# Eight result buffers, a full-height second down projection, and GpSimd's additions spread over the expert loop of a retention and mixture-of-experts layer

## What was changed

The diff has five parts.

1. `Y_BUFS` goes from 4 to 8; the four new buffers lie in `early_w`, where the q, k and v weights were. The store stays on SyncE's queue. The eviction of tile t now waits for the store of tile t-8.
2. The second down matmul takes 128 rows. Rows 48 to 127 of `w2_slab` are zeroed: slots 0 to 11 by GpSimd at the start (SyncE waits for it before its first expert load), slots 12 to 15 by VectorE after the k and v projections (SyncE waits for it before loads 12 to 15).
3. The copies of x to `resid` and the zero row move ahead of loads 12 to 15.
4. GpSimd adds the biases at two places of each ring of 16 tiles (k = 4 and 12), and the last two chunks in the last ring. The keys are scaled by ScalarE in the end stage, 16 activations of 3 x 32 columns between the steps of the shared expert, with a constant per head.
5. `sum_parts(0)` moves from the shared expert's loop to the first step of the retention loop, and the other sums move on by up to one step.

```diff
-Y_BUFS = 4
+Y_BUFS = 8
...
-        w2_sb = view(w2_slab, 0, RING, H)[0:F2]
+        w2_sb = view(w2_slab, 0, RING, H)
...
+        y_near = sb("y", [P, 4, H])
+        y_bufs = [y_near[:, b, :] for b in range(4)] + [early_w[:, b * H:(b + 1) * H] for b in range(Y_BUFS - 4)]
...
+            sp.wait_ge(w2_zero, 1)
             for s in range(RING):
                 if s == FIRST_LOADS:
+                    sp.dma_start(resid[0:T, :].rearrange("(c p) h -> p c h", p=P), x_v).then_inc(resid_done, 16)
+                    sp.dma_start(resid[T:RESID_ROWS, :], x[0:P, :]).then_inc(resid_done, 16)
+                    sp.dma_start(routed[TILES * P:(TILES + 1) * P, :], zero[:]).then_inc(zero_row_out, 16)
                     sp.wait_ge(rows_in[1], 16)
-                    sp.wait_ge(kv_ps, NC)
+                    sp.wait_ge(w2_zero, 2)
                 if s >= PACE:
                     sp.wait_ge(w_in[s - PACE], 32)
                 load_expert(s, s)
...
+            nc.gpsimd.memset(w2_slab[:, 0:FIRST_LOADS * H], 0.0).then_inc(w2_zero, 1)
...
             fetch(0, 0)
+            pool.wait_ge(kv_sb, NC)
+            pool.wait_ge(bias_in, 32)
             with pool.Fori(0, E // RING - 1) as i:
                 for k in range(1, RING + 1):
                     fetch(i * RING + k, k)
+                    if k in (4, 12):
+                        bias_kv(i * 2 + (k // 12))
...
-            def scale_k(c):
-                pool.wait_ge(y_ps, E - RING + KS_SLOT + c + 1)
-                G.tensor_tensor(ks[:, c, :], kv[:, c, 0:H], c_32("kscale"), ALU.mult)\
-                    .then_inc(ks_ready, 1)
...
+            def scale_k(h, chunks):
+                nc.scalar.activation(ks[:, chunks, h * D:(h + 1) * D], kv[:, chunks, h * D:(h + 1) * D], ACT.Identity,
+                                     scale=c_32("kscale")[:, h:h + 1]).then_inc(ks_ready, 1)
...
+                if n < 4:
+                    for h in (2 * n, 2 * n + 1):
+                        for first in range(0, NC, SEQ_CHUNKS):
+                            scale_k(h, slice(first, first + SEQ_CHUNKS - 1))
...
             w_low(0, 0)
+            dve.wait_ge(kv_ps, NC)
+            V.memset(w2_slab[:, FIRST_LOADS * H:RING * H], 0.0).then_inc(w2_zero, 1)
...
-            LAST_SUMS = [[(sum_parts, 1)], [(finish, 0), (sum_parts, 2)], [(finish, 1)], [(finish, 2), (sum_parts, 3)],
+            LAST_SUMS = [[(sum_parts, 0)], [(finish, 0), (sum_parts, 1)], [(finish, 1), (sum_parts, 2)], [(finish, 2), (sum_parts, 3)],
...
-                mm(ps[6 + k % 2][:, 0:H], aT[0:F2, k % 2, P:2 * P], w2_sb[0:F2, slot, :],
+                mm(ps[6 + k % 2][:, 0:H], aT[:, k % 2, P:2 * P], w2_sb[:, slot, :],
                    start=False, stop=True).then_inc(y_ps, 1)
```

More of the change, by code:

```diff
@@ L43 @@
 _at = 0
-for _n, _w in (("ident", P), ("mask8", 8), ("padrow", 1), ("iota_e", E), ("slot_e", E), ("slot_x", E), ("iota_s", P), ("gc", NG), ("kscale", H), ("qscale", NG * P), ("decay", HEADS * P)):
+for _n, _w in (("ident", P), ("mask8", 8), ("padrow", 1), ("iota_e", E), ("slot_e", E), ("slot_x", E), ("iota_s", P), ("gc", NG), ("kscale", HEADS), ("qscale", NG * P), ("decay", HEADS * P)):
     C32[_n] = (_at, _at + _w)
@@ L344, in _ @@
                 load_expert(s, s)
-            sp.dma_start(resid[0:T, :].rearrange("(c p) h -> p c h", p=P), x_v).then_inc(resid_done, 16)
-            sp.dma_start(resid[T:RESID_ROWS, :], x[0:P, :]).then_inc(resid_done, 16)
-            sp.dma_start(routed[TILES * P:(TILES + 1) * P, :], zero[:]).then_inc(zero_row_out, 16)
             def store_tile(t, k, row):
@@ L351, in store_tile @@
                 sp.sem_inc(sp_waited, 1)
-                sp.dma_start(row, y[:, k % Y_BUFS, :]).then_inc(y_out[k % Y_BUFS], 16)
+                sp.dma_start(row, y_bufs[k % Y_BUFS]).then_inc(y_out[k % Y_BUFS], 16)
             with sp.Fori(0, E // RING - 1) as i:
@@ L467, in fetch, with bias_kv @@
                 gather(k % AHEAD)
+            def bias_kv(c):
+                part = kv[:, c, :] if isinstance(c, int) else kv[:, bass.ds(c, 1), :].rearrange("p a h -> p (a h)")
+                G.tensor_tensor(part, part, bkv_sb[:], ALU.add).then_inc(kvb_ready, 1)
             fetch(0, 0)
+            pool.wait_ge(kv_sb, NC)
+            pool.wait_ge(bias_in, 32)
             with pool.Fori(0, E // RING - 1) as i:
@@ L484, in _ @@
                     fetch(E - RING + fetched_at(k), fetched_at(k))
[L485 to L495, removed]
+                if k in (2, 4):
+                    bias_kv(NC - 3 + k // 2)
             pool.wait_ge(ov_ready, 1)
@@ L511, in _ @@
                         out=resid, out_offset=bass.IndirectOffsetOnAxis(ap=ov_idx[:, 1:2], axis=0),
-                        in_=y[:, 0, :], in_offset=None, compute_op=ALU.add).then_inc(resid_done, 16)
+                        in_=y_bufs[0], in_offset=None, compute_op=ALU.add).then_inc(resid_done, 16)
             pool.wait_ge(y_ps, n_ov + TILES)
@@ L601, in expert_act @@
                 if not (isinstance(t, int) and t < 2):
-                    evac_y(t - 2, k - 2, isinstance(t, int) and t < 6)
+                    evac_y(t - 2, k - 2, isinstance(t, int) and t < Y_BUFS + 2)
                 if ahead >= 3:
@@ L609, in expert_act @@
                 evac_aT(t, k)
-            for k in range(6):
+            for k in range(Y_BUFS + 2):
                 expert_act(0, k)
             with act_e.Fori(0, E // RING - 1) as i:
-                for k in range(6, RING + 6):
+                for k in range(Y_BUFS + 2, RING + Y_BUFS + 2):
                     expert_act(i, k)
-            for k in range(6, RING + EXTRA):
+            for k in range(Y_BUFS + 2, RING + EXTRA):
                 expert_act(E // RING - 1, k, ahead=min(3, RING + EXTRA - 1 - k))
@@ L636, in _ @@
                     act_e.wait_ge(resid_done, j * 16 + 32)
-                    nc.scalar.copy(y[:, 0, :], ps[6][:, 0:H]).then_inc(y_sb, 1)
+                    nc.scalar.copy(y_bufs[0], ps[6][:, 0:H]).then_inc(y_sb, 1)
             act_e.wait_ge(y_ps, n_ov + TILES)
+            act_e.wait_ge(kvb_ready, NC)
+            act_e.wait_ge(late_in, 32)
             act_e.wait_ge(shared_in, 64)
+            def scale_k(h, chunks):
+                nc.scalar.activation(ks[:, chunks, h * D:(h + 1) * D], kv[:, chunks, h * D:(h + 1) * D], ACT.Identity,
+                                     scale=c_32("kscale")[:, h:h + 1]).then_inc(ks_ready, 1)
             last = FS - 2 * P
@@ L1374, in _ @@
             pe.wait_ge(qs_ready, NG)
-            pe.wait_ge(ks_ready, NC - NC // SEQ_CHUNKS)
+            pe.wait_ge(ks_ready, HEADS * (NC // SEQ_CHUNKS))
             shared_down(0)
```

21 lines of the change are left out of this document (8 added, 13 removed).

## What the kernel has to compute

```
x   = x + retention(xn) + moe(xn)
retention: q, k, v = xn@W + b, 8 heads of 32; causal with a decay g per head,
           chunk by chunk: out = ((q k^T) * D) v + (q * g^(i+1)) S,
           S = g^C * S + (k * g^(C-1-j))^T v
moe:       scores = softmax(xn @ gate^T), 64 experts, the best 6 of each token, weights normed to 1
           routed = sum over 6 experts of comb * (silu(g) * u) @ w_down,  F = 176
           shared = the same with one expert of width 352, no weight
```

## Baseline

| what | value |
|---|---|
| time, median of 3 runs | 311.47 us (310.45 to 313.72) |
| time of the profiled execution | 310.64 us |
| its span, first to last instruction | 308.8 us |
| mean granted TensorE clock | 0.938 of full speed |
| TensorE (PE) busy | 281.8 us, 91% |
| VectorE (DVE) / ScalarE (ACT) / GpSimd (POOL) busy | 193.9 / 165.6 / 157.4 us |
| moved by DMA | 67.36 MB, mean 218 GB/s |

### Its profile

How to read it: one execution, slowest core, us unless ns; L and a number is a source line. 1 busy time by engine, 2 the same in 40 slices (tenths; PEclk the granted TensorE clock), 3 DMA queues, 4 the chain that set the end, 5 groups by cost and what they waited for, 6 DMA issues and landing times.

```text
span 308.8 us, 6264 instructions
## 1 busy us (share of the span) xinstructions
PE 281.8 (91%) x1586; PEld 210.0 (68%) x1586; DVE 193.9 (63%) x475; ACT 165.6 (54%) x451; POOL 157.4 (51%) x145
## 2 busy tenths in 40 slices
PE   8778596999999999999999999969999999999950
PEld 7645474777777777777777777746754548999950
DVE  3669746755555566665655557997725468527781
ACT  1477246677777777777777777644642334204200
POOL 1286537533333333333333337896106887777860
PEclk9999989999999999999999999995999998558995
DMA  6998406999998999999999999940116333343440
GB/s 207 343 371 275 163 21 211 372 345 290 292 293 283 299 289 286 297 282 290 293 293 300 278 316 294 339 167 17 54 68 207 96 92 96 111 119 105 133 122 18
DMA packets 35305, 67.36 MB, mean 218 GB/s; under 512 B 6110, under 2 KB 22650, under 8 KB 35267
## 3 DMA queue, kind: packets, MB, share of 16 engines
q1 hardware_dynamic: 29504, 51.61, 50.9%
q0 software_dynamic: 5776, 15.48, 16.8%
HBM read 58.84 MB, written 12.19 MB: 230 GB/s over the span
## 4 chain that ended last, share of the span: by engine, by line
DMA 43%; POOL 15%; DVE 12%; PE 11%; issue 11%; SPq 5%; POOLq 1%; ACT 1%; DVEq 0%; ACTq 0%
DMA w_slab<-in_w 36%; POOL w_split L454 7%; SPq L359 3%; PE ps L1216 3%; POOL early_w L454 3%; DMA routed<-y 2%; POOL end_of_ring L454 2%; PE ps L1245 2%; POOL digits L454 2%; DVE one_hots L762 2%; DMA digits<-table,gcol 2%; PE ps L1244 2%; DMA x_slab<-in_x 1%; DVE one_hots L772 1%; PE ps L1133 1%
## 5 line engine op out<-in xcount | busy, mean ns | idle before, releaser
L445 POOL DMA_INDIRECT digits<-table,gcol x65 | 67.6, 1039 | 95.7 <-DVE gcol L932 87.3
L1216 PE MATMUL ps<-w_split,xT_both 128*128 128x352 f32 x390 | 81.2, 343 | 4.1 <-DVE xT_both L820 2.7
L1216 PEld LDWEIGHTS ps<-w_split,xT_both 128*128 128x128 f32 x390 | 61.6, 190 | 26.3 <-issue 22.9
L807 DVE SCALAR_TENSOR_TENSOR act_slab<-ps,digits,sg 128x176 f32<-128x176 f32 x64 | 25.6, 400 | 57.7 <-ACT sg L571 53.2
L815 DVE TENSOR_TENSOR w_split<-w_ring,w_split 128x704 fp32r<-128x704 f32 x65 | 58.5, 901 | 1.0 <-ACT w_split L559 0.5
L559 ACT CAST w_split<-w_ring 128x704 fp32r<-128x704 f32 x65 | 50.9, 784 | 0.0
L584 ACT COPY y<-ps 128x256 f32<-128x256 f32 x65 | 24.3, 374 | 44.4 <-PE ps L1245 42.0
L1245 PE MATMUL ps<-w_slab,act_slab 48*128 48x256 f32 x130 | 45.9, 433 | 0.0
L1244 PE MATMUL ps<-w_ring,act_slab 128*128 128x256 f32 x130 | 39.9, 390 | 0.0
L1245 PEld LDWEIGHTS ps<-w_slab,act_slab 48*128 48x128 f32 x130 | 19.4, 187 | 22.2 <-issue 22.2
L454 POOL DMA_INDIRECT w_split<-routed,key_idx x24 | 26.7, 1111 | 7.3 <-issue 7.3
(11 more groups left out here) (177 smaller groups left out, 404.5 us busy)
## 6 DMA issues: line engine op xcount, KB each, us to landing
w_ring<-in_w SPq DMA_DIRECT2D x65, 480.0 KB, 4.0
routed<-y SPq DMA_DIRECT2D x65, 128.0 KB, 4.4
w_slab<-in_w SPq DMA_DIRECT2D x65, 48.0 KB, 4.8
digits<-table,gcol POOLq DMA_INDIRECT x65, 4.9
x_slab<-in_x SPq DMA_DIRECT2D x4, 256.0 KB, 3.7
table<-tab_slab POOLq DMA_DIRECT2D x1, 1024.0 KB, 8.4
resid<-in_x SPq DMA_DIRECT2D x1, 1024.0 KB
tab_slab<-resid SPq DMA_DIRECT2D x2, 512.0 KB, 4.4
```

What stands on the lines that cost most here:

```text
L445: pool.indirect_dma_start(out=rows[:, r, :], out_offset=None, in_=table, in_offset=bass.IndirectOffsetOnAxis(ap=gcol[:, r:r + 1], axis=0), ...
L807: V.scalar_tensor_tensor(act[:, k % 2, 0:F], ps[2 + k % 2][:, F:2 * F], comb, sg[:, k % 2, :], ALU.mult, ALU.mult).then_inc(act_sb, 1)
L1216: ins = mm(ps[2 + k % 2][:, 0:2 * F], rr(a[:, k % 2, h * P:(h + 1) * P]), rr(b[:, k % (2 if b is w_lo else 4), h * 2 * F:(h + 1) * 2 * F]) ...
```

## Timing with the edit

The edit saved 5.8% of the run time.

The changed kernel takes 293.39 us (median of 4 runs, 291.93 to 295.0) against 310.96 us of the kernel before beside it: ratio 0.942, 95% interval 0.934 to 0.951. The forecast was 290.0 (282 to 299), faster. The profiled execution takes 291.93 us with a span of 290.0, where 287.3 was forecast. Medians are of all executions, while ratios leave out those more than 1.5% above the fastest of the same kernel beside it, so a median and its ratio can stand apart.

The account below looks back on a forecast made before the run. TensorE at 2.65 us a tile and SyncE's load queue at 2.72 a step were taken as near-joint bounds. The last eviction moves from 229.5 to 208.0 (194.3 + 13.2 + 0.5), so 311.47 - 21.5 = 290.0 us, range 282 to 299.

Parts of the forecast that it names:

- Height: Second down matmul on 128 rows: two height changes a tile go, 0.20 us each; TensorE's period 2.65 becomes 2.25.
- The upper bound of 2.45: Highest new TensorE period, us a tile, if the float32 to float32r step itself holds back gate_up's first load.
- The queue as the next bound: SyncE's loads stay at 2.72 us a step, 0.47 a tile behind TensorE; load 47 issued at 185.1, buffers full near tile 43.
- The release of tile 57 by the store of tile 49: Near the loop's end: tile 57's eviction waits for tile 49's store, landing at 194.3, 10 us behind TensorE's own 184.3.
- The seven tiles behind it: Last tiles after tile 57: 13.2 us at TensorE's 2.25, plus 0.5 for VectorE's index work; last eviction at 208.0.
- the 2.65 to 2.80 that the range allowed: SyncE queue's pace in us a step assumed for the range, worth 3 us either way.
- Eight buffers: Result buffers in the loop: fill as the queue falls 0.47 us a tile behind; evictions then wait for stores eight tiles before.
- The rival in which the queue gets out of the way: Loop loads speed up to 2.53 us a step using the DMA engines' free 7%; time 281.6; chance 15%.
- The copies: Copies of x moved ahead of loads 12 to 15: load 3 comes 3.1 us earlier, at 65.4; bounds 0 and 3.1.
- The additions: GpSimd's bias additions spread out: no 3.37 us VectorE hold or lower clock in the last ring; 0, up to 1.2 each for two.
- ScalarE's scalings and the zeroing: End-stage key scalings and early zeroing of weight rows cost 0; at most 0.4 for scalings, 0.9 for VectorE's zeroing.
- The rival of half clock: TensorE's clock falls while waiting for the queue: once near tiles 55 to 57, 294.5, 10%; lasting from tile 43, 338, 3%.

Follow-up runs that it names:

- the first profile: Profile of the changed kernel, unaltered, from its first timing beside the kernel before: profiled execution 291.93 us; median 293.39 us, ratio 0.942.
- the second profile: Profile of the changed kernel run once more, unaltered, as base for later runs: 296.87 us, ratio 0.957 to the kernel before.

## Afterwards

### Why the prediction was right, and by how much its terms were off

*Height, right in the sum.* Forecast: 2 x 0.20 less, 2.25 a tile; measured 2.27, with no idle time ahead of either load. The upper bound of 2.45 is out. Undoing it shows the cause. The two halves aren't equal, though: in the median tile 0.09 goes between the down matmuls (0.53 to 0.43), 0.19 from the second of them to gate_up (0.63 to 0.43), and another 0.09 inside gate_up. I had priced both changes of height at the 0.20 of L1244 behind 48 rows; that the sum is right all the same is luck. The rule from the Trainium skill's page "TensorE: Matmul & The Clock Gate", Part 3, "The mechanism" (a weight load overlaps matmuls in flight only when it goes to other row groups; the same section names the background weight buffer as another way) is not borne out: the 128-row load at 102.63 lies beside the 128-row matmul at 102.41 without idle time.

*The queue as the next bound, right, and sized a little short.* The queue takes 2.765 a step where I carried over 2.72; 44 steps make that 2.0 us, all of the difference at load 47 (187.07 against 185.1). The waits appear at tile 35, not 43; the slower queue explains part of that (35 x 0.045 = 1.6 us, about three tiles at 0.5). The release of tile 57 by the store of tile 49 doesn't occur in the first profile. The last such wait came two tiles earlier, at tile 55, for the store of tile 47; from there the ordinary work of two tiles gave 196.28 for tile 57, against 194.3. In the second profile it does occur, at 201.57. The seven tiles behind it took 14.3 and 14.2 (13.2 + 0.5 forecast), the end stage 79.4 and 79.3 (79.3). In the first profile 2.0 + 0.6 + 0.1 is the 2.7 us between the forecast span and the measured one. In the second the queue's 2.864 a step lies outside the 2.65 to 2.80 that the range allowed, which had no term for loads in pairs; 296.87 is inside the range only by the room left for the copies and the additions.

*Eight buffers: needed with two loads in flight, for the reason given, but as a cushion.* Forecast was that they fill up, and they do. In the kernel before, with its four, height gains nothing (0.999); in the changed kernel with four, three of four executions lie at 305.75 to 311.97. I had not seen that the queue itself can get slower once evictions wait for stores, with its loads in pairs.

*The rival in which the queue gets out of the way, rightly given a small chance, but with a wrong argument.* I took the 7% of free DMA time as its room and priced it at 281.6 with 2.53 a step. The landing time of two loads was the bound. One more load in flight gives 281.4, with a load every 2.28 us, less than the 2.53 that I thought the most the DMA engines had room for, and with TensorE's 2.27 as the new bound. That the two times agree is chance.

*The copies, right in mechanism, sized somewhat too high.* Load 3 did come at 65.4 as forecast. Counted from the loop's first load the copies cost 2.1 us (putting them back) to 2.6 (the kernel before), not 3.1; the rest of the 3.0 is a loop that began 0.5 earlier in that profile.

*The additions, right in mechanism.* No 64-column operation of the last ring is held (0.22 us), and the granted clock stays at 1.00. Late, the same hold of 3.37 returns. The Trainium skill's page "SBUF — State Buffer", section "Who interferes with whom", says that a VectorE instruction with two SBUF inputs contends with a GpSimd instruction that reads SBUF; the operation held has two such inputs, and the trace agrees. The gain is hidden in the changed kernel, where stores set the pace, and, with the key scaling, is 6.1 us where TensorE does.

*ScalarE's scalings and the zeroing, rightly at nothing.* Each four scalings take 1.16 us, and 1.26 to 2.14 of idle time remains ahead of ScalarE's next silu; the end stage has its old length. No run undoes these alone. The rival of half clock didn't occur: TensorE was idle for 3.8 us of the 52 from 135 to 187, and the granted clock stayed at 1.00.

A version beats both kernels: the changed kernel with three loads in flight, 281.4 us with eight buffers, 281.6 with four. Its loop is bound by TensorE's 2.27 us a tile, and 79 us of end stage follow.

### What to carry to other kernels

When two resources are within a few per cent of each other, price each edit with the other one's pace as the limit: here a faster TensorE alone and a deeper load queue alone each brought nothing, and both together brought 6% at once. Read a queue's pace as landing time divided by the transfers in flight before reading the DMA busy share as a capacity; the chain that hops from landing to landing is the sign. Buffers between a faster producer and a slower queue only put off the wait, and once it comes the queue can become slower itself: here its loads then went in pairs, at 3.0 to 3.1 us a load where evenly issued ones took 2.7 to 2.8.

### What was not expected of the hardware

A DMA share of 0.93 left room: the same 16 engines moved 297 GB/s at 0.93 and 339 at 0.98.

The end stage didn't react to TensorE. Busy time from 258 to 281 us, the kernel before, then the changed one, with its stretch from 212 to 270:

```profile
258.00:281.00 23.00, 23.00 (x153) 22.13 (x149) 13.09 (x26) 5.37 (x27) 18.11 (x17) 0.55 0.39 115
```

```profile
258.00:281.00 23.00, 10.73 (x114) 10.34 (x114) 10.94 (x23) 2.86 (x12) 17.60 (x17) 0.76 0.38 113
212.00:270.00 58.00, 56.19 (x439) 42.98 (x437) 39.28 (x73) 24.06 (x88) 44.11 (x41) 1.00 0.41 121
```

Before, TensorE worked through this stretch at a granted clock of 0.55, near 1.2 GHz, and its last retention matmul was at 297.7; now it ran at a granted clock of 1.00 from 212 to 270 us and was done at 268.7, 29 us earlier. Yet the end stage took 79.4 us instead of 79.3: GpSimd's gathers, 65.8 us from the first to the last (213.70 to 279.48), set it: the chain that ended last runs through them up to 278.18, and only the last chunk's sums and output follow. Why the clock had fallen there before, and doesn't now, was not tried.
